# Value products of two attention tiles at once, in a fused attention and feed-forward kernel

### What does this kernel compute?

```python
x = L0_attn_x                                  # (8, 1024, 512) float32
xn = layernorm(x)
# attention part: four heads of 128, joined and mixed by warboss_w (512 x 512)
local  = softmax(q_l @ k_l.T * scale) @ v_l                 # all 1024 keys
sparse = softmax(where(s >= 102nd largest of the row, s, -1e9)) @ v_s
mem    = memory head (64 entries);  pred = small two-layer head with exact gelu
s = concat([local, sparse, mem, pred]) @ warboss_w + warboss_b
# feed-forward part: width 2048
g = silu(relu(xn @ w1 + b1) @ w2 + b2)
return x + s * g
```

### Which lines change?

Slots go in pairs. The transposed probabilities of two tiles lie side by side in `pT_s` (hi of both, lo of both), and the value products of a head are made for both tiles at once: three passes of 256 columns per key block, the sparse head in the even slot that follows the pair, the local head in the odd slot that ends it. The masked probabilities of the sparse head get two buffers, and one transposition moves to a later slot. The mix of the heads runs two slots after its tile's scores, so VectorE reads both mixes of a pair in the odd slot (after rounds 1 and 7), and the rounds at which it takes the maximum of the local scores and the reciprocal of their sum depend on the slot's parity. The feed-forward weights are kept in two rings (w1 two deep, w2 four deep) and stored to scratch in another order; the input of the residual has two buffers; the work after the last slot comes in another order.

```diff
-    W_RING, TL_RING = 4, 4
+    W1_RING, W2_RING, TL_RING = 2, 4, 4
...
-        ffn = sb("ffn2", [P, W_RING, 2, 2, D], F32R)
+        w1 = sb("w1s", [P, W1_RING, 2, D], F32R)
+        w2 = sb("w2s", [P, W2_RING, 2, D], F32R)
...
-        prob = sb("prob", [P, 2, S], F32)
+        prob = sb("prob", [P, 3, S], F32)
         pT = sb("pT", [P, 2, 512], F32)
-        pT_s = sb("pT_s", [P, TILES, 2, P], F32R)
-
-        at = sb("at", [P, 2, 2, P], F32)
-        at_hi = sb("at_hi", [P, 2, P], F32R)
-        at_lo = sb("at_lo", [P, 2, P], F32R)
-        mixed = sb("mixed", [P, HTILES, D], F32)
+        pT_s = sb("pT_s", [P, TILES, 2, 2, P], F32R)
+
+        at = sb("at", [P, 2 * P], F32)
+        at_hi = sb("at_hi", [P, 2, 2 * P], F32R)
+        at_lo = sb("at_lo", [P, 2, 2 * P], F32R)
+        mixed = sb("mixed", [P, 2, D], F32)
         gate = sb("gate", [P, HTILES, D], F32)
-        xin = sb("xin", [P, D], F32)
+        xin = sb("xin", [P, 2, D], F32)
...
-        R_SUMS, R_GATE, R_MAX, R_INVERSE, R_MIX = 2, 4, 4, 5, 10
+        R_SUMS, R_GATE = 2, 4
+        R_MAX, R_INVERSE = (5, 3), (6, 4)
+        R_MIX_EVEN, R_MIX_ODD = 1, 7
...
+                        def finished():
+
+                            if not known_first(m, HTILES):
+                                store(m - 4, b if T >= 4 else b - 1, (T - 4) % TILES)
+                            if not known_first(m, 2):
+                                load_x(m - 2, b if T >= 2 else b - 1, (T - 2) % TILES)
+                            load_tl(m + 2, T + 2, m + 2 if T < TILES - 2 else nb * TILES + T + 2 - TILES)
+
                         if T == TILES - 1:
                             wait_alone(sp, ss_done, m + 1, sp_passed)
                             load_kv(U_KS, nb)
-                        load_ffn(C + 4, T * HC + 4)
-                        if not known_first(m, HTILES):
-                            store(m - 4, b if T >= 4 else b - 1, (T - 4) % TILES)
-                        if not known_first(m, HTILES - 1):
-                            load_x(m - 3, b if T >= 3 else b - 1, (T - 3) % TILES)
-                        load_ffn(C + 5, T * HC + 5)
                         if T == 0 and not known_first(b, 1):
-                            wait_alone(sp, pv_done, 2 * m, sp_passed)
-                            load_kv(U_VS, b)
+                            wait_alone(sp, pv_done, m - 1, sp_passed)
+                            load_kv(U_VL, b)
+                        load_w1(C + 2, c + 2)
+                        if T == 0:
+                            load_xn(2 * b + 1, 1, 2 * b + 1)
+                        if T == HTILES:
+                            load_xn(2 * b + 2, 0, 2 * nb)
+                        load_w2(C + 3, c + 3)
+                        load_w1(C + 3, c + 3)
                         if T == TILES - 1:
                             wait_alone(sp, sl_done, m + 1, sp_passed)
                             load_kv(U_KL, nb)
-                        load_ffn(C + 6, T * HC + 6)
+                        load_w2(C + 4, c + 4)
+                        if T % 2 == 1:
+                            finished()
+                        load_w1(C + 4, c + 4)
+                        if T == 0 and not known_first(b, 1):
+                            wait_alone(sp, pv_done, m, sp_passed)
+                            load_kv(U_VS, b)
+                        load_w2(C + 5, c + 5)
+                        if T % 2 == 0:
+                            finished()
+                        load_w1(C + 5, c + 5)
+                        load_w2(C + 6, c + 6)
+                        if T == 0 and known_first(b, 1):
+                            load_kv(U_VL, 0)
+                            load_kv(U_VS, 0)
...
-                def head_out(i, head):
-
-                    act.wait_ge(pv_done, i + 1)
-                    nc.scalar.activation(at[:, head, :, :], o[:, 0:2 * P].rearrange("p (i n) -> p i n", n=P), ACT.Copy)
-                    nc.scalar.activation(at_hi[:, head, :], o[:, 0:P], ACT.Copy).then_inc(at_h, 1)
+                def head_out(g, head):
+
+                    act.wait_ge(pv_done, g + 1)
+                    if not known_first(g, 1):
+
+                        act.wait_ge(at_l, g)
+                    nc.scalar.activation(at[:, :], o[:, 0:2 * P], ACT.Copy)
+                    nc.scalar.activation(at_hi[:, head, :], o[:, 0:2 * P], ACT.Copy).then_inc(at_h, 1)
...
+                def sparse_exponents(m, T):
+                    act.wait_ge(nms_ready, m + 1)
+                    nc.scalar.activation(prob[:, 1 + T % 2, :], sc[:, T % 2, :], ACT.Exp,
+                                         bias=nms[:, T % 2:T % 2 + 1]).then_inc(es_ready, 1)
+
+                def local_probabilities(m):
+                    act.wait_ge(nml_ready, m + 1)
+                    nc.scalar.activation(prob[:, 0, :], scores[:, :], ACT.Exp, bias=nml[:, :], scale=SCALE,
+                                         accum_out=sums[:, 0:1]).then_inc(el_ready, 1)
+                    act.wait_ge(invl_ready, m + 1)
+                    nc.scalar.activation(prob[:, 0, :], prob[:, 0, :], ACT.Copy, scale=inv[:, 0:1])\
+                        .then_inc(pl_ready, 1)
...
-                            head_out(2 * m - 2, 0)
-                        if some:
-                            sparse_probabilities(m - 1)
-                        if some:
-                            transposed(2 * m - 1)
+                            sparse_probabilities(m - 1, 1 + (T - 1) % 2)
+                            transposed(m - 1, 0)
                         chunk(C + 1, c + 1)
-
-                        act.wait_ge(nms_ready, m + 1)
-                        nc.scalar.activation(prob[:, 1, :], sc[:, T % 2, :], ACT.Exp, bias=nms[:, T % 2:T % 2 + 1])\
-                            .then_inc(es_ready, 1)
-                        if not known_first(m, HTILES):
-                            gates(m - HTILES, T % HTILES)
-                        if some:
-                            head_out(2 * m - 1, 1)
-
-                        act.wait_ge(nml_ready, m + 1)
-                        nc.scalar.activation(prob[:, 0, :], scores[:, :], ACT.Exp, bias=nml[:, :], scale=SCALE,
-                                             accum_out=sums[:, 0:1]).then_inc(el_ready, 1)
-                        act.wait_ge(invl_ready, m + 1)
-                        nc.scalar.activation(prob[:, 0, :], prob[:, 0, :], ACT.Copy, scale=inv[:, 0:1])\
-                            .then_inc(pr_ready, 1)
-                        chunk(C + 2, c + 2)
-                        transposed(2 * m)
+                        if T % 2 == 0:
+                            if some:
+                                transposed(m - 1, 1)
+                            sparse_exponents(m, T)
+                            if not known_first(m, HTILES):
+                                gates(m - HTILES, T % HTILES)
+                            chunk(C + 2, c + 2)
+                            local_probabilities(m)
+                            if some:
+                                head_out(m - 1, 1)
+                        else:
+                            sparse_exponents(m, T)
+                            if not known_first(m, HTILES):
+                                gates(m - HTILES, T % HTILES)
+                            local_probabilities(m)
+                            chunk(C + 2, c + 2)
+                            transposed(m - 1, 1)
                         chunk(C + 3, c + 3)
+                        if T % 2 == 1:
+                            head_out(m - 1, 0)
...
-                def transposed(i):
+                def transposed(g, t):
+                    i = 2 * g + t
                     for j in range(2):
                         pool.wait_ge(pT_h, 2 * i + j + 1)
                         half = slice(j * HTILES, (j + 1) * HTILES)
-                        lo(pT_s[:, half, 1, :], pT[:, j, :].rearrange("p (t n) -> p t n", n=P), pT_s[:, half, 0, :], pT_l)
-
-                def head_out(i, head):
-                    pool.wait_ge(at_h, i + 1)
-                    lo(at[:, head, 0, :], at[:, head, 0, :], at_hi[:, head, :], at_left)
-                    pool.wait_ge(at_left, i + 1)
-                    nc.gpsimd.tensor_tensor(at_lo[:, head, :], at[:, head, 0, :], at[:, head, 1, :], ALU.add)\
-                        .then_inc(at_l, 1)
+                        lo(pT_s[:, half, LOW, t, :], pT[:, j, :].rearrange("p (t n) -> p t n", n=P),
+                           pT_s[:, half, HI, t, :], pT_l)
+
+                def head_out(g, head):
+                    pool.wait_ge(at_h, g + 1)
+                    lo(at_lo[:, head, :], at[:, :], at_hi[:, head, :], at_l)
...
-                            head_out(2 * m - 2, 0)
-                        if some:
-                            transposed(2 * m - 1)
+                            transposed(m - 1, 0)
                         chunk(C + 1, c + 1)
-                        if some:
-                            head_out(2 * m - 1, 1)
```

(247 more changed lines are left out.)

53 lines of the change are left out of this document (23 added, 30 removed).

### What did one profiled run look like?

The page is one execution under the profiler, slowest core; times in us unless marked ns, Lnnn a source line. Parts: engine busy times, 40 slices in busy tenths (PEclk is TensorE's granted clock), DMA queues, the critical chain, the costliest instruction groups (busy, mean ns, idle before and its releaser), DMA issues.

```text
span 2677.6 us, 42173 instructions
## 1 busy us (share of the span) xinstructions
PE 2600.9 (97%) x13412; PEld 2196.6 (82%) x13412; DVE 2333.7 (87%) x5217; ACT 1402.9 (52%) x2439; POOL 1182.0 (44%) x1055
## 2 busy tenths in 40 slices
PE   6999999799999999999999999999999999999997
PEld 5888888678888888888888888888888888888885
DVE  6555655489999999999999999999999999999996
ACT  5777777544445444454454444454544454445443
POOL 4444444323444444444444444444444444444444
PEclk9999999899999999999999999999999999999998
DMA  6777777774555455545564455545554655465544
GB/s 217 296 302 266 301 297 300 294 277 154 195 189 221 158 190 191 220 163 196 190 228 163 183 202 210 184 176 209 201 189 161 228 187 195 165 231 180 189 157 153
DMA packets 131413, 562.89 MB, mean 210 GB/s; under 512 B 14033, under 2 KB 27537, under 8 KB 89617
## 3 DMA queue, kind: packets, MB, share of 16 engines
q1 hardware_dynamic: 131216, 560.42, 56.6%
HBM read 426.16 MB, written 134.22 MB: 209 GB/s over the span
## 4 chain that ended last, share of the span: by engine, by line
PE 77%; DMA 1%; issue 1%; DVE 1%; POOL 0%; SPq 0%; ACT 0%; POOLq 0%; DVEq 0%
PE hid L64 9%; PE hid L66 9%; PE hid L65 9%; PE acc L66 9%; PE acc L65 8%; PE acc L64 8%; PE o L1228 6%; PE scores L1214 4%; PE o L66 2%; PE o L65 2%; PE o L64 2%; PE scores L64 2%; PE scores L65 2%; PE scores L66 2%; PE o L1231 2%; DMA ffn<-ffn_scratch 1%
## 5 line engine op out<-in xcount | busy, mean ns | idle before, releaser
L1113 DVE MAX8 top_l<-larger 128x8 f32<-128x512 f32 x832 | 573.3, 689 | 13.2
L977 POOL TENSOR_TENSOR h_lo<-h,h_hi 128x512 fp32r<-128x512 f32 x256 | 335.0, 1309 | 513.6 <-ACT h_hi L896 513.1
L1130 DVE MATCH_REPLACE8 larger<-top_l,larger 128x512 f32<-128x512 f32 x768 | 518.9, 676 | 0.0
L977 POOL TENSOR_TENSOR pT_s<-pT,pT_s 128x512 fp32r<-128x512 f32 x256 | 326.6, 1298 | 407.2 <-ACT pT_s L907 407.2
L64 PE MATMUL hid<-xnT,ffn 128*128 128x512 f32 x1024 | 412.2, 403 | 5.1 <-DMA ffn<-ffn_scratch 3.1
L66 PE MATMUL hid<-xnT,ffn 128*128 128x512 f32 x1024 | 401.3, 392 | 0.0
L65 PE MATMUL hid<-xnT,ffn 128*128 128x512 f32 x1024 | 400.8, 391 | 0.0
L64 PE MATMUL acc<-ffn,h_hi 128*128 128x512 f32 x1024 | 398.7, 389 | 1.0 <-DVE gate L1061 1.0
L66 PE MATMUL acc<-ffn,h_lo 128*128 128x512 f32 x1024 | 399.4, 390 | 0.0
L65 PE MATMUL acc<-ffn,h_hi 128*128 128x512 f32 x1024 | 399.0, 390 | 0.0
L906 ACT ACTIVATE pT<-scores 128x512 f32<-128x512 f32 x256 | 154.3, 603 | 369.8 <-PE scores L1214 369.8
(11 more groups left out here) (171 smaller groups left out, 5586.8 us busy)
## 6 DMA issues: line engine op xcount, KB each, us to landing
ffn<-ffn_scratch SPq DMA_DIRECT2D x259, 1024.0 KB, 4.9
kv<-kv_scratch SPq DMA_DIRECT2D x34, 1024.0 KB, 8.5
xnT<-xnT_scratch SPq DMA_DIRECT2D x68, 512.0 KB, 8.2
tl<-tile_scratch SPq DMA_DIRECT2D x66, 512.0 KB, 5.7
xnT_scratch<-xnT SPq DMA_DIRECT2D x16, 2048.0 KB, 12.5
kv_scratch<-kv_out SPq DMA_DIRECT2D x32, 1024.0 KB, 5.9
tile_scratch<-tiles_out SPq DMA_DIRECT2D x16, 2048.0 KB, 7.7
xin<-in_L_attn_x SPq DMA_DIRECT2D x18, 1024.0 KB, 8.2
```

Source lines behind the costliest of these rows:

```text
L977: return nc.gpsimd.tensor_tensor(out_, value, hi_.bitcast(F32), ALU.subtract).then_inc(ready, 1)
L1113: l_step = count(nc.vector.max(top_l[:, own], larger[:, :]))
L1130: l_step = count(nc.vector.match_replace(larger[:, :], top_l[:, own], larger[:, :], LOWEST))
```

### What were the times without the change?

| | |
|---|---|
| median of 3 runs | 2679.05 us (2678.76 to 2679.41) |
| the profiled execution | 2679.57 us, span 2677.6 us |
| granted TensorE clock, mean | 0.992 of full |
| from 620 to 2640 us of the span (second stage): PE, DVE, ACT, POOL busy | 2013.55, 1937.19, 987.01, 904.52 of 2020 us |
| from 2640 us to the end: PE, DVE, ACT, POOL busy | 17.75, 12.56, 8.61, 18.91 of 38 us |
| chain that ended last, whole span | PE 77%, DMA 1%, issue 1%, DVE 1% |
| the two last loads of xin in that chain | 2.66 and 2.87 us |
| idle time of DVE between 800 and 2500 us before L1045 of the first slot of a batch (releaser "issue") | 22.7 us, 6 times |

### What did the forecast say?

The prediction had TensorE bound the second stage before and VectorE become the bound after. It summed 2679 - 17 (VectorE's waits) - 5 (tail) = 2657 us and predicted 2656 us, with a range of 2642 to 2670.

### What happened to the run time?

Run time stayed within half a per cent, down by 0.41%.

| | before | after |
|---|---|---|
| median | 2679.36 us (6 runs, 2678.76 to 2681.72) | 2668.32 us (6 runs, 2664.53 to 2672.5) |
| ratio | | 0.9959, 95% interval 0.9948 to 0.9969 |
| span of the profiled execution | 2677.6 us | 2662.7 us |

The change makes the kernel faster by 11 us, 0.4%.

A forecast was written before the change was run, and what follows sets the result against it.

The forecast's parts named there:

- TensorE's saving, 56 us of work: Second stage: value products of two tiles take 2.83 us instead of 3.70, 0.87 us less per slot, 56 us over 64 slots.
- VectorE becomes the bound and its waits turn into gain, 17 us: Second stage: VectorE's 13.7 us of waits for scores between 800 and 2500 us are slack, 0.26 us per slot, 17 us.
- The waits of 0.6 us per slot on masked probabilities and mixes: Second stage: TensorE would give about 0.6 us per slot back as waits on masked probabilities and mixes.
- the stalls at the start of a batch: VectorE's stalls at the start of each batch were expected to stay; no size given.
- VectorE's work: Second stage: VectorE's work was taken as neither cut nor thinned by the change.
- The late mixes and maxima leave a microsecond of room in the odd slots, so they add nothing: Odd slots: by the order as read, late mixes and maxima leave about a microsecond of room and should add no time.
- The tail, 5 us: Work after the last slot: the second buffer hides one or two xin loads of 2.66 and 2.87 us, about 5 us less.

### Why was the prediction wrong?

The forecast was 2656 us, 23 us less; the kernel became faster, but by 11 us.

**The main cause.** In the new order TensorE needs VectorE's results so early that a lag of VectorE is paid at once. VectorE is held up at every jump back of its loop over the batches, 4.3 to 5.0 us, and has more to do in the two slots of a batch with sums (the four additions that empty the accumulators of a finished half of the feed-forward network). With VectorE's loop written out, so that VectorE has no jump, the changed kernel takes 2642.8 us instead of 2668.3; the kernel before with the same edit takes 2678.3 instead of 2679.1. With the stall out of the way the change is worth 35 us. So about 25 us of its gain go to one stall of VectorE, which the old order absorbed: there TensorE's first f2 (the second product of the network) of a new half, which writes where the sums are read, came 13.67 us into the slot and now comes after 11.22, while the sums begin at 10.22 in both. VectorE's room fell from about 2.8 to 0.4 us (estimates: the sums' first addition takes 0.6 us), and behind the room the old order gave VectorE slots of 31.1 to 32.2 us, in slots of 32.83 us of TensorE, to catch up.

**TensorE's saving, 56 us of work: right.** A head of two tiles, forecast at 2.83 us, took 2.88 us, against 3.70 before. That is 52 us over the kernel.

**VectorE becomes the bound and its waits turn into gain, 17 us: wrong, the step that failed.** The forecast read VectorE's 13.7 us of waits for scores as slack that the faster TensorE would turn into gain. They rose to 22.2 us over the same stretch (800 to 2500 us of the trace), and the term gave less than half: a batch became 0.96 us shorter, which is 8 us over eight batches. The waits of 0.6 us per slot on masked probabilities and mixes, which the forecast had TensorE pay instead, are not in the trace: TensorE waited on the sums and on at_lo, in two slots of eight. VectorE alone is not the bound: 61 us less work for TensorE (the value products without their third pass) made the kernel 32 us faster, and taking VectorE's sums one round later, with no more work for anybody, made it 40 us slower. Over a batch VectorE's own work and stalls came to about 259.7 us of 263.2 and TensorE's work to about 256; neither fills the time. With no room between them a slot takes as long as the slower of the two in that slot: TensorE in the plain ones (32.0 to 32.1 us), VectorE in those with sums (33.0, some 34.4) and with the jump (36.4 on average); this is read from the waits and the distances of one trace. The sum to make was of the larger one slot by slot, not the larger of two sums; made that way before its run, the kernel without the third pass was expected at 2638 us and took 2636.3. The forecast had the stalls at the start of a batch as a part that stays. They stayed, but in the kernel before they were free, and now they cost 25 us. VectorE's work also fell a little, which the forecast had as fixed: its operation on `smaller` took 720 ns on average between 620 and 2600 us and not 826, the one on `ranked` 220 and not 460, so 2.7 us less per batch. That a two-input operation of VectorE takes longer when GpSimd has just begun to work beside it is in both traces: `larger` took 1.50 us at 1100.51 in the kernel before, with GpSimd busy from 1100.17, and 1.67 us at 1585.70 in the changed one, with GpSimd busy from 1585.53, but 0.69 us at 1558.18 in the kernel before, with GpSimd idle. The Trainium skill has the two engines share one port pair of SBUF (SBUF — State Buffer, SBUF: two separate sides). The traces agree, but no run here isolates it.

**The late mixes and maxima leave a microsecond of room in the odd slots, so they add nothing: right for those slots, but the room is missing in others.** In the odd slots TensorE has no recorded wait in the second stage. The look at the order did not go over the even slots that also take sums. There TensorE waited 13.6 us for the sums and 7.9 us for at_lo, the remainder of the head output that the mix needs, which comes late when VectorE's maximum and reciprocal of the local scores do. These are one cause and not two: with the sums one round of VectorE's search earlier the first wait fell to 5.4 us and the second rose to 25.9 (from 9.2 over the same, longer stretch, 620 to 2600 us); with the local maximum earlier too, at_lo fell to 5.2 and a third wait, for the local probabilities, appeared with 15.5 us. The two kernels took 2675.3 and 2666.6 us against 2668.3. Before the sums were moved a round earlier, 12 us were expected of it, which was wrong for the same reason as the forecast: that forecast counted the wait that ends last and not the lag behind it.

**The clock: left out, small.** The changed kernel has three stretches of six or seven matmuls at half clock, behind waits of TensorE of 3.65, 1.84 and 3.45 us. Two windows of its trace behind the second (from and to; the length; busy us and instructions of PE, PEld, DVE, ACT and POOL; granted clock; DMA share; GB/s):

```profile
1846.00:1848.00 2.00, 2.00 (x6) 1.53 (x5) 0.01 (x1) 0.75 (x1) 0.00 (x0) 0.50 0.08 27
...
1850.00:1852.00 2.00, 2.00 (x15) 1.75 (x14) 2.00 (x4) 1.08 (x2) 0.00 (x0) 1.00 0.99 412
```

The granted clock is 0.50, the level of 1.2 GHz, and 1.00, that of 2.4, a few us later. Matmuls of 512 columns start 0.43 us apart in the one and 0.23 in the other, so these three stretches cost about 4 us. Between 620 and 2600 us there were eleven with the sums a round later, none in the kernel before, and one with VectorE's loop written out, behind a wait of 2.46 us. Each stood behind a wait of TensorE, but other waits of 1.6 to 3.1 us were not followed by one. The mean clock is 0.991 in the fastest run of the changed kernel and 0.988 in the slowest, 8 us apart; 0.3% of 2670 us is 8 us, so the clock may account for the spread, which is not shown, as only the fastest has a trace. The Trainium skill (TensorE: Matmul & The Clock Gate, What's actually happening) has the same two levels; the trace agrees.

**The tail, 5 us: about right.** Two loads of the residual's input, 2.66 and 2.87 us, stood in the last stretch of the kernel before's chain; the changed kernel's has none; no run takes the second buffer alone, so its share is not shown. From the last jump of TensorE to the end the kernel before takes 296.4 us and the changed one 290.9; less the 1 us that a batch gains, the tail gave 4.5 us.

**What stays open.** About 0.9 us in each slot with sums, where at_lo still comes late (9.2 us of waits in the kernel with VectorE's loop written out), was not removed together with the jump.

### What carries over to other kernels?

When two engines run nearly level, compare them slot by slot and ask at each meeting how late the other may be; total busy times and total waits say nothing of that, and a wait that is moved forward only shows the lag at the next meeting. Before an order is tightened, look for what makes an engine late once per loop (a jump, an extra task in one slot of four): a queue of work between the engines had hidden it for nothing. If shortening one wait lengthens another, stop moving meetings and remove the lag.

### What did the runs show of the hardware?

- The jump back of VectorE's loop held VectorE up 3.5 to 4.1 us each time in the kernel before and 4.3 to 5.0 in the changed one (3.3 to 5.3 over all kernels with the loop), and no such stall is left with the loop written out, although the program is longer. The Trainium skill (Runtime: NRT & Kernel Launch, Instruction fetch mechanics) says that a taken branch to a page outside the current window has to be fetched before execution goes on. The traces with and without the jump agree, though none shows the fetch itself.
- TensorE's own jump cost it 0.3 to 3.3 us ahead of the first matmul of a batch, over all kernels.
- In the changed kernel and its variants half clock set in 0.5 to 1.9 us after TensorE had begun to work again, behind single waits of 1.8 to 6.2 us, for 4 to 13 matmuls of 512 columns; other waits of 1.6 to 3.1 us were followed by none, and what decides between them is not shown.
